# A fused attention and mixture-of-experts block on one core: heads normalised two groups at a time, variances on 64 partitions, row numbers copied from a table on GpSimd, and a shorter layer-norm chain

## The chip, the core and the metric

One core of one Trainium2 chip runs the whole program. The metric is the device time of one execution in microseconds. The engines are PE (TensorE, its weight loads shown as PEld), DVE (VectorE), ACT (ScalarE), POOL (GpSimd) and SP (SyncE, which issues most of the transfers). Each executes its own instructions in the order in which they were written, and waits on semaphores that the others count up.

## The reference

The input is 16 batches of 256 tokens of width 128. Cut to what matters:

```python
x = x + attention(layernorm(x))          # 16 heads of width d = 8, per batch of 256 tokens
#   q_c = q - mean(q), k_c = k - mean(k)             (over the 8 of a head)
#   logits = q_c . k_c / d  +  q_var * k_var / d      (q_var = sum(q_c**2) / (d - 1), k_var likewise)
#   out = softmax(logits) @ v, heads side by side, @ Wo.T
x = x + moe(layernorm(x))                # 8 experts, top 2 of a router, plus a shared expert
#   weights of the two experts from softmax(x @ Wg); each expert silu(x @ W1 + b1) @ W2 + b2
```

## The kernel before

The program has an attention phase, a shared expert, a routed-expert phase and a short final sum. The change touches the attention phase, which runs as a software pipeline of iterations i, one for each of 16 batches plus a lead and a tail. Each iteration works on several batches at once: the scores of batch i, the exponentials of batch i - 1 (and the end of i - 2), the output of batch i - 2, the second layer norm and the router of batch i - 3, and the scatter of batch i - 4. An iteration has eight units u = 0 to 7, and the order within a unit is written out by hand for each engine.

In a unit, PE issues two score matmuls (L689, one for each half q of the tokens; called S1 here). DVE takes the row maxima of each from PSUM (L942), and S1 of the next unit may overwrite a half only when its maximum is taken. Then PE issues the transposed scores of the batch before (L702, called ST), ACT takes their exponentials (L499), and in every second unit PE multiplies the probabilities with v (L714, called PV), which ACT copies to `oT` (L514). The maxima of a batch go back into the scores: DVE splits them in two bf16 parts (L954, L958), PE transposes them in unit 0 (L672), ACT copies them to `mT` (L504), SP sends them with two transfers into `qa` (L350), and ST of unit 2 waits for those transfers.

Between these, single steps are hung into the units of PE through `step_a` and `step_b`:

- `heads_out` (L578) transposes `oT` of one group of four heads into one of three spare PSUM banks (`MISC`, L231), and `normalise` (L777) on DVE takes the reciprocals of the denominators (L783) and multiplies (L789). It does so for group 1 in unit 0, group 2 in unit 1, group 3 in unit 3, and for group 0 in unit 7 of the iteration before. `misc` (L570) makes PE wait until the last reader of a bank is done; v of a batch (L623, unit 2) uses the bank of groups 1 and 2.
- The variances of the next batch are two matmuls of 16 columns (L594, L595) in unit 1, one for q and one for k, side by side in 512 columns of 16 partitions. ACT takes the high bf16 part (L485), DVE the low one (L905), SP sends both to DRAM (L357, L358).
- In unit 4 PE transposes the normalised rows `xrow` of batch i - 3 (L603, called X2T here), then in unit 5 multiplies with the router's weights (L610).

The rows come from POOL, in `rows_of_tokens` (L396): when DVE has written a first guess of one over the standard deviation (L827, called y0; it stands in unit 1 behind the first maximum), POOL runs a chain of 14 small steps (three Newton rounds L401 to L404, then L405 and L406), each waiting for the one before through a semaphore, then writes `xrow` (L411), copies `x2` (L414), copies the router's results of another batch (L426, L427), and issues four scatters (L434). The row number at the end of each row is written by DVE (L832), which keeps a running copy of the numbers in `idrun` and adds to it (L834).

Of the kernel before, what the change touches and what calls it, by code (L numbers as in the profile page):

```python
# [33 lines left out]
P = 128  # L34
# [6 lines left out]
HG = H // G  # L41
UNITS = H // 2
# [26 lines left out]
_COLS = [("ident", P), ("centre", P), ("centre_q", P), ("ind_q", H), ("ind_k", H), ("tri", P),  # L69
         ("iota8", NE), ("region", NE), ("ids", QT * TOPK), ("steps", NS), ("lower", NE * NE), ("tiles", TILES),  # L70
# [7 lines left out]
def constants():  # L78
# [9 lines left out]
    ind = (np.arange(P)[:, None] // D == np.arange(H)[None, :]).astype(np.float32)  # L88
# [8 lines left out]
    q, k = np.arange(QT)[None, :, None], np.arange(TOPK)[None, None, :]  # L97
    put("ids", (TOPK * (NT * np.arange(P)[:, None, None] + q) + k).reshape(P, QT * TOPK))
# [48 lines left out]
def block_kernel(nc, x, Wq, Wk, Wv, Wo, Wg, W1, b1, W2, b2, Ws1, bs1, Ws2, bs2, consts, out):  # L147
    ctx = ExitStack()
    with ctx:
# [24 lines left out]
        def con(name, rows=P):  # L174
# [22 lines left out]
        var_hi, var_lo = sb("var_hi", [H, 2, S], BF16), sb("var_lo", [H, 2, S], BF16)  # L197
# [8 lines left out]
        rden = sb("rden", [P, G, QT, HG])  # L206
# [4 lines left out]
        ve2, y2, t2, nmr2 = sb("ve2", [P, QT]), sb("y2", [P, QT]), sb("t2", [P, QT]), sb("nmr2", [P, QT])  # L211
        xrow = [sb(f"xrow{i}", [P, QT, TOPK, XW]) for i in range(2)]
        idrun = sb("idrun", [P, QT * TOPK])
# [17 lines left out]
        MISC = dict(OTT1=0, MT=1, VAR=2, OTT2=0, V=0, OTT3=2, T=0, X2T=1, QK=0, RT=1, ONT=2, WO=0, OTT0=1, POS=2)  # L231
# [5 lines left out]
            wo_ps x2_r x2c y0_r n2c xrow_r x2keep id_r idc x2t_ps x2nT_r xkeep rt_ps lg_r rtc v8_r keep_r taken_r pos_ps pos_r posc slot_r  # L237
# [46 lines left out]
        with nc.Block() as block:  # L284
            @block.sync
            def _(sp):
# [47 lines left out]
                def iteration(i, par):  # L334
# [18 lines left out]
                    if has(i, -1):  # L353
                        sp.wait_ge(s["var_lo_r"], b + 1)
                        for side, dram, hi, lo in ((0, dq, 0, 2), (1, dk, 1, 0)):
                            rows = dram[nxt][:, 3 * D:3 * D + 3, :]
                            sp.dma_start(rows[:, hi:hi + 2, :], var_hi[:, side, :].unsqueeze(1).to_broadcast([H, 2, S])).then_inc(s["rows_out"], 16)  # L357
                            sp.dma_start(rows[:, lo, :], var_lo[:, side, :]).then_inc(s["rows_out"], 16)  # L358
# [9 lines left out]
            def _(pool):  # L368
# [364 lines left out]
            def _(dve):  # L733
# [177 lines left out]
                def iteration(i, par):  # L911
# [36 lines left out]
                    if has(i, 0):  # L948
# [6 lines left out]
                        if late:  # L955
                            late.pop(0)()
# [385 lines left out]
```

## Time and profile before

| what | value |
|---|---|
| time, median of 3 runs | 582.35 us (582.03 to 582.72) |
| the profiled execution, its own time | 585.09 us |
| its span in the profile | 583.2 us |
| PE busy | 494.9 us (85%) |
| DVE busy | 388.0 us (67%) |
| ACT busy | 321.6 us (55%) |
| POOL busy | 270.8 us (46%) |

The span is counted from the first to the last recorded instruction of the profiled execution. The ends of matmuls are modelled, so a stretch of PE is best read from the starts of its instructions. A number in brackets at the end of a line of a timeline is the idle time of the engine just before, and what ended it.

### The profile page before, as it was taken

The numbers are of one execution on the slowest core, as the hardware profiler recorded it, in microseconds if no ns is written. First come the engines' busy times: TensorE is split into PE (matmuls) and PEld (weight loads), VectorE is DVE, ScalarE is ACT, GpSimd is POOL, SyncE is SP. The second block draws the span as 40 slices with busy tenths as digits, with TensorE's granted clock in tenths as the row PEclk, the third lists the DMA queues.
The fourth block names the chain that finished last, engine by engine and source line by source line (L and its number), as shares of the span: only waits on it lengthen the run. The fifth ranks groups of instructions, "written<-read, shape, count | busy, mean of one in ns | idle before, by whom it ended". The sixth has DMA issues, their size and how long they took to land.

```text
span 583.2 us, 14658 instructions
## 1 busy us (share of the span) xinstructions
PE 494.9 (85%) x4178; PEld 349.9 (60%) x4178; DVE 388.0 (67%) x1257; ACT 321.6 (55%) x727; POOL 270.8 (46%) x526
## 2 busy tenths in 40 slices
PE   3667999999889999999899877998899999999900
PEld 2222455555555555555555444987699999999900
DVE  5558776787788778777877745457565655556346
ACT  1213777667766676767676667353345444454533
POOL 4445303445644563455435545253025666666620
PEclk9987999999999999999999999898899999999965
DMA  8272331342222212221232100002302222222157
GB/s 260 61 223 54 99 89 42 88 119 68 57 58 77 72 46 62 73 71 42 72 82 59 35 12 15 20 10 84 85 22 81 67 75 81 70 77 68 45 173 259
DMA packets 63100, 45.94 MB, mean 79 GB/s; under 512 B 8787, under 2 KB 58555, under 8 KB 63052
## 3 DMA queue, kind: packets, MB, share of 16 engines
q1 hardware_dynamic: 58508, 36.92, 22.5%
q0 software_dynamic: 4544, 8.44, 4.4%
q8 instruction: 23, 0.38, 0.3%
q14 instruction: 25, 0.20, 0.1%
HBM read 25.19 MB, written 20.78 MB: 79 GB/s over the span
## 4 chain that ended last, share of the span: by engine, by line
PE 41%; issue 22%; POOL 16%; DVE 9%; DMA 5%; SPq 3%; POOLq 2%; ACT 1%; DVEq 0%; ACTq 0%
PE ps L1090 15%; PE ps L1079 4%; PE ps L1080 4%; PE ps L1081 4%; PE ps L714 3%; POOL xrows L434 3%; DVE negmax L942 3%; PE ps L689 3%; PE ps L702 2%; POOL t L401 2%; POOL y L404 2%; POOL t L403 2%; POOL t L402 2%; DMA ka<-dk 1%; DMA xs<-L_attn_x 1%
## 5 line engine op out<-in xcount | busy, mean ns | idle before, releaser
L942 DVE TENSOR_REDUCE negmax<-ps 128x2 f32<-128x512 f32 x256 | 171.4, 680 | 69.8 <-PE ps L689 67.3
L499 ACT ACTIVATE probs<-ps 128x512 f32<-128x512 f32 x256 | 138.6, 595 | 46.4 <-PE ps L702 46.0
L689 PE MATMUL ps<-ka,qa 128*128 128x512 bf16 x256 | 89.0, 396 | 17.4 <-DVE negmax L942 9.9
L702 PE MATMUL ps<-qa,ka 128*128 128x256 bf16 x512 | 79.3, 274 | 6.6 <-DMA qa<-mT 6.0
L434 POOL DMA_INDIRECT xrows<-xrow,slot x64 | 63.7, 996 | 20.5 <-issue 20.5
L714 PE MATMUL ps<-probs,vx 128*32 128x256 f32 x1024 | 69.5, 385 | 0.0
L1310 POOL DMA_INDIRECT orows<-vx,probs x40 | 42.1, 1053 | 51.3 <-DVE vx L1248 41.2
L702 PEld LDWEIGHTS ps<-qa,ka 128*128 128x128 bf16 x512 | 45.2, 100 | 31.1 <-ACT probs L499 12.2
L401 POOL TENSOR_TENSOR t<-y 128x2 f32<-128x2 f32 x48 | 9.7, 202 | 111.4 <-DVE y L827 105.7
L689 PEld LDWEIGHTS ps<-ka,qa 128*128 128x128 bf16 x256 | 24.1, 98 | 55.0 <-DVE negmax L942 40.2
L1310 POOL DMA_INDIRECT orows<-vx,ka x38 | 39.8, 1046 | 21.4 <-DVE vx L1248 13.3
L714 PEld LDWEIGHTS ps<-probs,vx 128*32 128x32 f32 x1024 | 29.5, 109 | 19.4 <-issue 10.1
L514 ACT ACTIVATE oT<-ps 128x256 f32<-128x256 f32 x64 | 24.1, 377 | 10.2 <-PE ps L714 8.8
L1148 ACT ACTIVATE fill<-ps,probs 128x256 f32<-128x256 f32 x40 | 15.7, 474 | 21.7 <-PE ps L1090 21.7
L583 PE MATMUL ps<-cst,oT 128*128 128x128 f32 x128 | 24.7, 275 | 1.9 <-DVE on L789 1.2
L393 POOL TENSOR_TENSOR xn<-xs,y 128x256 f32<-128x256 f32 (+1 forms) x16 | 10.0, 624 | 33.8 <-PE ps L630 17.8
L1148 ACT ACTIVATE fill<-ps,ka 128x256 f32<-128x256 f32 x40 | 15.7, 474 | 17.8 <-PE ps L1090 17.8
L1148 ACT ACTIVATE hid<-ps,probs 128x256 f32<-128x256 f32 x40 | 15.7, 474 | 17.5 <-PE ps L1090 17.5
L1079 PE MATMUL ps<-xT,probs 128*128 128x256 bf16 x80 | 22.4, 280 | 2.5 <-DVE xT L1180 2.5
L1148 ACT ACTIVATE hid<-ps,ka 128x256 f32<-128x256 f32 x36 | 14.1, 474 | 15.7 <-PE ps L1090 15.7
L1080 PE MATMUL ps<-xT,probs 128*128 128x256 bf16 x80 | 22.4, 280 | 0.0
L1081 PE MATMUL ps<-xT,probs 128*128 128x256 bf16 x80 | 22.4, 280 | 0.0
(206 smaller groups left out, 1130.7 us busy)
## 6 DMA issues: line engine op xcount, KB each, us to landing
qa<-dq SPq DMA_DIRECT2D x32, 128.0 KB, 2.1
ka<-dk SPq DMA_DIRECT2D x128, 32.0 KB, 1.9
probs<-xrows SPq DMA_DIRECT2D x20, 129.0 KB, 2.2
ka<-xrows SPq DMA_DIRECT2D x19, 129.0 KB, 2.2
dq<-qk_parts SPq DMA_DIRECT2D x16, 128.0 KB, 2.3
dk<-qk_parts SPq DMA_DIRECT2D x16, 128.0 KB, 2.4
w1f<-L_ffn_W SPq DMA_DIRECT2D x1, 2048.0 KB, 9.0
records<-L_ffn_W SPq DMA_DIRECT2D x8, 256.0 KB, 3.3
```

The lines of the kernel that those rows point to most:

```text
L434: nc.gpsimd.indirect_dma_start(out=xrows, out_offset=bass.IndirectOffsetOnAxis(ap=slot[par][:, n:n + 1], axis=0), in_=xrow[par][:, q, k, : ...
L499: nc.scalar.activation(probs[g % 2][:, 2 * (k % 2) + a, :, :].rearrange("p q t -> p (q t)"), ps_st[a], ACT.Exp).then_inc(s["exp_r"], 1)
L689: nc.tensor.matmul(ps_s1[q][:, :, :], qa[par][:, g, q * P:(q + 1) * P], ka[par][:, g, j:j + 2, :], start=True, stop=True).then_inc(s["s1_p ...
L702: last = nc.tensor.matmul(ps_st[a][:, q * S:(q + 1) * S], ka[bp][:, g, j, q * P:(q + 1) * P], qa[bp][:, g, :], start=True, stop=True)
L714: last = nc.tensor.matmul(ps_pv[ROWS * j:ROWS * (j + 1), 0:S], vx[bp][:, q, HG * g + j, :], probs[g % 2][:, j, q, :], start=q == 0, stop=q ...
L942: nc.vector.tensor_reduce(negmax[:, q, 2 * u:2 * u + 2], ps_s1[q], AX.X, ALU.max, negate=True).then_inc(s["max_r"], 1)
L1079: nc.tensor.matmul(ps_h[m % 2][:, f, :], high[:, at], xT[m][:, 0, :], start=True, stop=False)
L1080: nc.tensor.matmul(ps_h[m % 2][:, f, :], high[:, at], xT[m][:, 1, :], start=False, stop=False)
L1081: last = nc.tensor.matmul(ps_h[m % 2][:, f, :], low[:, at], xT[m][:, 0, :], start=False, stop=True)
L1090: last = nc.tensor.matmul(ps_y[y][:, q, :], hid[m % 2][:, f, q * P:(q + 1) * P], w[:, REC_W2 + f * E:REC_W2 + (f + 1) * E], start=f == 0, ...
L1148: last = nc.scalar.activation(hid[m % 2][:, f, :], ps_h[m % 2][:, f, :], ACT.Silu, bias=w[:, REC_B1 + f:REC_B1 + f + 1])
L1310: nc.gpsimd.indirect_dma_start(out=orows, out_offset=bass.IndirectOffsetOnAxis(ap=xg[j][:, q, E:XW].bitcast(I32), axis=0), in_=yb[j][:, q, ...
```

## The change

- Groups of heads go two by two: `heads_out` makes four transposes into a whole bank, for groups 0 and 1 in unit 0 and for groups 2 and 3 in unit 3, and `normalise` takes one reciprocal and one product for each pair. The steps in unit 7 and unit 1 are gone, and so are the DVE steps at the iteration's end and in unit 2.
- The variance matmuls use 32 columns each (the table's other 16 columns are zeros), at the column positions 0 and 32 of the array. q lies in partitions 0 to 31 and k in 32 to 63 of the same 256 columns, so that ACT's and DVE's steps take 64 partitions x 256 rather than 16 x 512.
- The row numbers of all batches stand in the table of constants. POOL copies four columns into `xrow`, and DVE's two instructions for it and their semaphores are gone. The table grows from 686 to 782 columns.
- POOL's chain: -mean and -variance/2 are made first, as one step of two instructions. A Newton round is two steps rather than four; each step is a pair of `tensor_scalar` instructions on one column (one for each half of the tokens) that take one or two operands per partition from memory. A last product ends it: 8 waited steps, 15 instructions, where there were 14 and 14.

```diff
-_COLS = [..., ("ind_q", H), ("ind_k", H), ..., ("ids", QT * TOPK), ...]
+_COLS = [..., ("ind_q", ROWS), ("ind_k", ROWS), ..., ("ids", (NT + 2) * TOPK), ...]
-        MISC = dict(OTT1=0, MT=1, VAR=2, OTT2=0, V=0, OTT3=2, T=0, X2T=1, QK=0, RT=1, ONT=2, WO=0, OTT0=1, POS=2)
+        MISC = dict(OTT0=0, MT=1, VAR=2, V=0, OTT1=2, T=0, X2T=1, QK=0, RT=1, ONT=2, WO=0, POS=2)
                 def rows_of_tokens(b, par):
-                    pool.wait_ge(s["y0_r"], b + 1)
-                    c = Chain(pool, s["n2c"], 14, b, s["passed"])
+                    wait_apart(pool, s["passed"], (s["y0_r"], b + 1))
+                    c = Chain(pool, s["n2c"], 8, b, s["passed"])
+                    nc.gpsimd.tensor_scalar(nm2[:, :], mv2[:, :, 0], -1.0, 0.0, ALU.mult, ALU.add)
+                    c(nc.gpsimd.tensor_scalar(h2[:, :], ve2[:, :], -0.5, 0.0, ALU.mult, ALU.add))
                     for _ in range(3):
-                        c(nc.gpsimd.tensor_tensor(t2[:, :], y2[:, :], y2[:, :], ALU.mult))
-                        c(nc.gpsimd.tensor_tensor(t2[:, :], t2[:, :], ve2[:, :], ALU.mult))
-                        c(nc.gpsimd.tensor_scalar(t2[:, :], t2[:, :], -0.5, 1.5, ALU.mult, ALU.add))
-                        c(nc.gpsimd.tensor_tensor(y2[:, :], y2[:, :], t2[:, :], ALU.mult))
-                    c(nc.gpsimd.tensor_tensor(t2[:, :], mv2[:, :, 0], y2[:, :], ALU.mult))
-                    c(nc.gpsimd.tensor_scalar(nmr2[:, :], t2[:, :], -1.0, 0.0, ALU.mult, ALU.add))
+                        for q in range(QT):
+                            y = y2[:, q:q + 1]
+                            last = nc.gpsimd.tensor_scalar(t2[:, q:q + 1], y, y, h2[:, q:q + 1], ALU.mult, ALU.mult)
+                        c(last)
+                        for q in range(QT):
+                            y = y2[:, q:q + 1]
+                            last = nc.gpsimd.tensor_scalar(y, t2[:, q:q + 1], 1.5, y, ALU.add, ALU.mult)
+                        c(last)
+                    c(nc.gpsimd.tensor_tensor(nmr2[:, :], nm2[:, :], y2[:, :], ALU.mult))
                     c.done()
                     wait_apart(pool, s["passed"], (s["scat"], 16 * QT * TOPK * (b - 1)))
+                    n = QT * TOPK
+                    nc.gpsimd.tensor_copy(xrow[par][:, :, :, E:].bitcast(I32)..., con("ids")[:, bass.ds(n * b, n)].unsqueeze(2))
...
-                def heads_out(b, g):
-                    pe.wait_ge(s["ot_r"], G * b + g + 1)
-                    bank = misc(f"OTT{g}", "on_r", G * b + g + 1)
+                def heads_out(b, h):
+                    pe.wait_ge(s["ot_r"], G * b + GP * (h + 1))
+                    bank = misc(f"OTT{h}", "on_r", 2 * b + h + 1)
                     for q in range(QT):
-                        last = nc.tensor.transpose(bank[:, q * P:(q + 1) * P], oT[:, g, q * P:(q + 1) * P], con("ident"))
+                        for n in range(GP):
+                            at = slice((q * GP + n) * P, (q * GP + n + 1) * P)
+                            last = nc.tensor.transpose(bank[:, at], oT[:, GP * h + n, q * P:(q + 1) * P], con("ident"))
...
-                        nc.tensor.matmul(bank[0:H, 0:S], con("ind_q"), qk_sq[:, 0, :], start=True, stop=True)
-                        nc.tensor.matmul(bank[0:H, S:2 * S], con("ind_k"), qk_sq[:, 1, :], start=True, stop=True).then_inc(s["var_ps"], 1)
+                        nc.tensor.matmul(bank[0:ROWS, 0:S], con("ind_q"), qk_sq[:, 0, :], start=True, stop=True, tile_position=(0, 0))
+                        nc.tensor.matmul(bank[ROWS:2 * ROWS, 0:S], con("ind_k"), qk_sq[:, 1, :], start=True, stop=True,
+                                         tile_position=(0, ROWS)).then_inc(s["var_ps"], 1)
...
-                    def numbers():
-                        wait(dve, s["scat"], 16 * QT * TOPK * (b - 1))
-                        wait(dve, s["idc"], b)
-                        nc.vector.tensor_copy(xrow[par]..., idrun[:, :].unsqueeze(2)).then_inc(s["id_r"], 1)
-                        dve.wait_ge(s["id_r"], b + 1)
-                        nc.vector.tensor_scalar(idrun[:, :], idrun[:, :], float(TOPK * QT), None, ALU.add).then_inc(s["idc"], 1)
...
-                        put(normalise(i - 2, 1), (0, 1), (1, 0))
-                        put(normalise(i - 2, 2), (2, 0), (2, 1))
-                        put(normalise(i - 2, 3), (3, 1), (4, 0))
+                        put(normalise(i - 2, 0), (0, 1), (1, 0))
+                        put(normalise(i - 2, 1), (3, 1), (4, 0))
```

## Rows read from the trace of the kernel before

**Rows 1.** By stretch: its us; busy us (count) of PE, PEld, DVE, ACT, POOL; clock:

```profile
94.78:291.48 196.70, 181.13 (x1591) 105.86 (x1591) 154.02 (x542) 136.31 (x290) 95.83 (x255) 1.00 0.25 68
364.35:368.30 3.95, 3.95 (x23) 3.70 (x21) 0.00 (x0) 0.08 (x1) 3.04 (x4) 0.57 0.17 50
```

**Rows 2.** Timeline of PE (start us, us, line, op, shapes, count, idle before), one iteration:

```profile
235.26 0.59 PE L689 MATMUL ps<-ka,qa 128*128 128x512 bf16 x2
241.74 0.39 PE L689 MATMUL ps<-ka,qa 128*128 128x512 bf16 x1 [0.52 <-DVE negmax L942]
241.96 0.38 PE L583 MATMUL ps<-cst,oT 128*128 128x128 f32 x2
242.18 0.60 PE L702 MATMUL ps<-qa,ka 128*128 128x256 bf16 x4
244.65 0.60 PE L594 MATMUL ps<-qk_sq,cst 128*16 128x256 f32 x2
245.62 0.61 PE L702 MATMUL ps<-qa,ka 128*128 128x256 bf16 x4
247.20 0.61 PE L702 MATMUL ps<-qa,ka 128*128 128x256 bf16 x4 [0.32 <-DMA qa<-mT]
249.00 0.68 PE L623 MATMUL ps<-wvT,xnT 128*128 128x128 f32 x4 [0.20 <-DVE on L789]
249.52 0.59 PE L689 MATMUL ps<-ka,qa 128*128 128x512 bf16 x2
250.83 0.85 PE L689 MATMUL ps<-ka,qa 128*128 128x512 bf16 x2
252.12 0.44 PE L603 MATMUL ps<-cst,xrow 128*128 128x128 f32 x2 [0.44 <-POOL xrow L411]
254.89 0.59 PE L689 MATMUL ps<-ka,qa 128*128 128x512 bf16 x2
```

**Rows 3.** Timeline of DVE in the same iteration:

```profile
249.94 1.29 DVE L942 TENSOR_REDUCE negmax<-ps 128x2 f32<-128x512 f32 x2 [1.08 <-PE ps L689]
```

**Rows 4.** Timelines of ACT and SP in the same iteration:

```profile
242.60 1.08 ACT L499 ACTIVATE probs<-ps 128x512 f32<-128x512 f32 x2 [0.89 <-PE ps L702]
243.57 1.00 ACT L504 ACTIVATE mT<-ps 8x1024 bf16<-8x1024 bf16 x1
244.59 1.18 SPq L350 DMA_DIRECT2D qa<-mT  x2
```

**Rows 5.** Who waited for whom, the span and from 336 us: total us, times, longest:

```profile
PE ps L603 <- POOL xrow L411: 9.0, 16, 2.0
PE ps L603 <- POOL xrow L411: 3.5, 3, 2.0
PE ps L702 <- DMA qa<-mT: 6.0, 15, 1.6
```

**Rows 6.** Timeline of POOL in the same iteration:

```profile
245.48 0.19 POOL L401 TENSOR_TENSOR t<-y 128x2 f32<-128x2 f32 x1 [5.63 <-DVE y L827]
250.97 1.09 POOL L411 TENSOR_SCALAR xrow<-x,y,nmr 128x256 f32<-128x256 f32 x2 [0.37 <-POOL nmr L406]
251.51 0.55 POOL L411 TENSOR_SCALAR xrow<-x,y,nmr 128x256 f32<-128x256 f32 x1
252.01 0.39 POOL L414 COPY xs<-x 128x256 f32 x1
252.35 0.19 POOL L426 COPY logits<-lg 128x16 f32 x1
252.49 0.19 POOL L427 COPY top<-v 128x16 f32 x1
```

**Rows 7.** Timeline of PE after the last scores:

```profile
363.31 0.44 PE L603 MATMUL ps<-cst,xrow 128*128 128x128 f32 x2 [2.02 <-POOL xrow L411]
```

**Rows 8.** DMA issues (KB each, median us to landing):

```profile
xs<-L_attn_x SPq DMA_DIRECT2D x1, 1792.0 KB, 8.3
```

**Rows 9.** The page's granted clock in 40 slices (tenths):

```profile
PEclk9987999999999999999999999898899999999965
```

More of the change, by code:

```diff
@@ L41 @@
 HG = H // G
+GP = G // 2
 UNITS = H // 2
@@ L66 @@
 MAGIC = float(0x5F3759DF)
-_COLS = [("ident", P), ("centre", P), ("centre_q", P), ("ind_q", H), ("ind_k", H), ("tri", P),
-         ("iota8", NE), ("region", NE), ("ids", QT * TOPK), ("steps", NS), ("lower", NE * NE), ("tiles", TILES),
+_COLS = [("ident", P), ("centre", P), ("centre_q", P), ("ind_q", ROWS), ("ind_k", ROWS), ("tri", P),
+         ("iota8", NE), ("region", NE), ("ids", (NT + 2) * TOPK), ("steps", NS), ("lower", NE * NE), ("tiles", TILES),
          ("part", TQ)]
@@ L96, in constants @@
     put("region", np.arange(NE)[None, :] * REGION)
-    q, k = np.arange(QT)[None, :, None], np.arange(TOPK)[None, None, :]
-    put("ids", (TOPK * (NT * np.arange(P)[:, None, None] + q) + k).reshape(P, QT * TOPK))
+    put("ids", TOPK * NT * np.arange(P)[:, None] + np.arange((NT + 2) * TOPK)[None, :])
     put("steps", np.arange(NS)[None, :] * TT)
@@ L484, in iteration @@
                             wait(act, s["rows_out"], ROWS_OUT * b)
-                            nc.scalar.activation(var_hi[:, :, :], mi["VAR"][0:H, :].rearrange("p (a t) -> p a t", a=2), ACT.Copy).then_inc(s["var_hi_r"], 1)
+                            nc.scalar.activation(var_hi[:, :], mi["VAR"][0:2 * ROWS, 0:S], ACT.Copy).then_inc(s["var_hi_r"], 1)
                         if u == 4 and has(i, 3):
@@ L512, in iteration @@
                             act.wait_ge(s["pv_ps"], G * b + g + 1)
-                            wait(act, s["ott_ps"], G * (b - 1) + g + 1)
+                            wait(act, s["ott_ps"], GP * (b - 1) + g // GP + 1)
                             nc.scalar.activation(oT[:, g, :], ps_pv[:, 0:S], ACT.Copy).then_inc(s["ot_r"], 1)
@@ L611, in step_a @@
                         last.then_inc(s["rt_ps"], 1)
-                    if u == 7 and has(i, 1):
-                        heads_out(i - 1, 0)
                 def step_b(i, par, u):
-                    if u == 1 and has(i, 2):
-                        heads_out(i - 2, 2)
                     if u == 2 and has(i, 0):
@@ L922, in iteration @@
                         _, _, *rest = statistics(i - 3, 1 - par, taken_before=2)
-                        put(rest, (0, 0), (0, 1), (1, 0), (4, 1))
+                        put(rest, (0, 0), (0, 1), (1, 0))
                         put(route(i - 3), (5, 0), (5, 1), (6, 0), (6, 0), (6, 1), (6, 1))
@@ L946, in iteration @@
                             shared(n)
-                    late = list(normalise(i - 1, 0)) if has(i, 1) else []
                     if has(i, 0):
@@ L954, in iteration @@
                         c.count(nc.vector.tensor_copy(m_parts[:, :, :, 0, :], neg))
-                        if late:
-                            late.pop(0)()
                         c.ready()
                         nc.vector.tensor_tensor(m_parts[:, :, :, 1, :], neg, m_parts[:, :, :, 0, :], ALU.subtract).then_inc(s["m_r"], 1)
-                    for work in late:
-                        work()
                     if has(i, 2):
```

55 lines of the change are left out of this document (28 added, 27 removed).

## The prediction

> **What bounds the kernel now.** Begin with the busy time by stretch: over the ten iterations from one X2T at 94.78 to another at 291.48 us PE is busy for 181 of 196.7 us at full granted clock, DVE for 154 and POOL for 96 [rows 1]. An iteration takes 19.67 us. PE is the nearest to a bound, but its ends are modelled, so I read one iteration from the starts on PE's timeline [rows 2]. It falls into two halves. From S1 of unit 5 (235.26) to the second S1 of the next unit 0 (241.74), 6.48 us, PE waits for DVE: the row at 241.74 stood idle for a maximum. From there to the next S1 of unit 5 (254.89), 13.15 us, PE is ahead of DVE for most of the time, and three waits interrupt it. Together that is 19.63 us. The change takes no instruction out of the DVE half between those two S1: the router, the residual and the maxima stay. All that counts is the PE half.
>
> Its three waits are these [rows 2]: ST of unit 2 (247.20) for the maxima's transfer, v (249.00) for DVE's product of heads, and X2T (252.12) for POOL's rows. Over the span X2T waited all 16 times, 9.0 us in modelled gaps, and ST of unit 2 waited 15 times [rows 5].
>
> **The change part by part.** I take the second S1 of unit 0 as the start and follow PE.
>
> *Transposes.* A pair takes 0.22 us (241.96 to 242.18 [rows 2]). The pair that leaves unit 7 lay in the DVE half and gives nothing. Unit 0 gets two more, ahead of its ST. This is on the path to the wait in unit 2: ST of unit 0, two exponentials on ACT (242.60), `mT` behind them (243.57), SP's two transfers (244.59), ST of unit 2 at 247.20 [rows 2, 4]. All of it moves 0.22 us later.
>
> *Variances.* The four passes take 0.97 us (244.65 to 245.62 [rows 2]). Two column positions working at once would halve that, so it is between 0 and -0.49 us for PE; the pair of transposes that leaves unit 1 frees 0.22 more. Both lie ahead of ST of unit 2, and that is set by the transfer. PE only waits longer there, so I take 0. The shorter ACT and DVE steps lie before the same wait and give 0 too. If the transfer did not set that ST, the 0.49 would count (a rival, below). ST of unit 2 moves by +0.22.
>
> *v.* It now waits for the product of groups 0 and 1, made a whole unit earlier on DVE. The 0.20 us goes [rows 2].
>
> *Unit 3* gets two more transposes, 0.22. S1 of unit 3 starts at 249.52; its two maxima run from 249.94 for 1.29 us [rows 3], to 251.23; the second S1 of unit 4 can start only then, at about 251.30 (250.83 + 0.85, less the 0.39 of one such matmul). PE was free for it at 251.05. The 0.22 fits into that wait. Without that cover it would cost 0.22.
>
> *X2T* could start 0.22 after 251.30, at 251.52, and starts at 252.12: 0.60 us of wait, which POOL ended. With the +0.22 and -0.20 above, PE could gain at most 0.58 an iteration. Next late there is DVE's second maximum of unit 3.
>
> *POOL's chain* decides how much of this comes. Before, 14 steps take 5.49 us from the first (245.48) to `xrow` (250.97), 0.39 each [rows 6]. The new chain has seven pairs and a single step, and then the copy of the numbers. A small POOL instruction follows another without a wait after 0.14 us (252.35 to 252.49), so a pair is 0.53 if operands taken from memory are free. Lower bound: 7 x 0.53 + 0.39 + 0.14 = 4.24, a saving of 1.25. Twelve of the 15 instructions take one or two operands per partition from memory, and the only such instruction before is `xrow`'s. One `xrow` follows another after 0.54 us, a copy follows it after 0.50, and a copy of as many elements is followed after 0.34 [rows 6]. If all of the 0.16 and the 0.04 is the price of the operands, each instruction costs 0.20 more: 4.24 + 12 x 0.20 = 6.64, which is 1.15 longer than now. I take 0.05 each: entering such an instruction costs 0.04 more than entering a copy, which is where reads ahead of the body would show, and the 0.16 I put down to the second arithmetic operation on 256 elements, which a column of one does not have. So 4.24 + 0.60 = 4.84, 0.65 saved.
>
> The chain begins with y0, which is behind the first maximum of unit 1 and so behind unit 0: between 0 and 0.22 later. I take 0.12, since the transposes of the maxima no longer wait for a product. X2T then comes 0.65 - 0.12 = 0.53 earlier, inside the 0.58. POOL's later steps (copy, scatters, next layer norm) follow the chain and come earlier with it; POOL idled 5.63 us before y0 [rows 6], which covers the copy it takes over. DVE's two removed instructions and its fewer reciprocals and products lie where DVE waits for PE: 0.
>
> *Sum.* X2T meets scores in 13 iterations (batches 0 to 12): 13 x -0.53 = -6.9. The last three waits total 3.5 us, the longest 2.0 [rows 5]; the chain lies bare there: -0.65, -0.65 and about -0.5, -1.8. Behind the longest (X2T at 363.31 [rows 7]) the granted clock is 0.57 for 3.95 us, so mostly at the lower of its levels, 1.2 rather than 2.4 GHz [rows 1]: 3.95 x 0.43 = 1.7 us lost. A wait of 1.6 us for `mT`'s transfer [rows 5] left the clock at full in the slices up to 350 us [rows 9]; the wait of 2.0 would become 1.4, so I count the fall as gone, -1.7. The larger table moves 96 x 4 x 128 bytes = 49 KB ahead of the tokens, whose 1792 KB take 8.3 us [rows 8]: +0.2. Together -10.2 us on the profiled execution's 585.09, so 574.9. The runs' median is 0.47% lower than that execution, so 572.2 there.
>
> **Rivals.** *Operands are dear on POOL (slower).* The place is the 12 instructions with operands from memory; the price is 0.16 each, all that `xrow` takes beyond a copy. The chain is 4.24 + 1.92 = 6.16, 0.67 longer; X2T comes 0.67 + 0.12 = 0.79 later in 13 iterations, +10.3, and 0.67 in three more, +2.0; with +0.2 the profiled execution takes 597.6, the median 594.8. It decides from 0.094 us an instruction (1.25 - 12 x 0.094 = 0.12). For it: no small instruction of that kind is in the trace, and 0.16 is what the one large row shows. Against it: a small two-operand product lasts 0.19 like a small one-operand copy (245.48 against 252.35 [rows 6]), so a second read in an instruction is not dear.
> On this the Trainium skill has a rule, GPSIMD Engine Reference, section 7 (Performance pitfalls for Q7 kernels): many small read commands cost about 102 cycles each and don't overlap with the one before. At the page's 1.2 GHz two reads would be an estimate of 0.17 us an instruction, which would give this rival's sum, about 595; the equal 0.19 of the two small rows speaks against it, the 0.16 of `xrow` for it, and no run here has yet shown it on one column.
>
> *The chain is about as long as now.* At 0.09 an instruction 0.17 is saved: 13 x -0.05, three times -0.17 and +0.2 make -1.0; the fall of the clock stays. 584.1, so 581.4.
>
> *The transfer does not set ST of unit 2.* If exponentials and `mT` start as early as before in spite of the two transposes, or the transfers land sooner, the variances count. 0.49 more in 13 iterations, -6.4: 565.8. Against it: that row stood idle for the transfer in 15 iterations [rows 5], and the change puts work ahead of it. That the two column positions might run one after the other would cost nothing, as long as this wait is there.
>
> **How the numbers follow.** Forecast (0 to 0.07 an instruction) 0.50, from 570.5 to 577.5: with free operands the 0.58 binds (13 x -0.58 = -7.5, and -2.7 in the tail), with 0.07 the chain saves 0.41 (13 x -0.29, three times -0.41, the fall of the clock stays). As long as now, 0.18, 577.5 to 584. Dear operands 0.22, 584 to 602. Transfer not binding 0.10, 563 to 569. The predicted time is 572.2. The range from 566 to 586 leaves out half of the last case and most of the third, under 0.2 together. A difference of 0.2%, 1.2 us, is about what a measurement of this kernel can tell from none. Faster: 0.50 + 0.10 + 0.08 of the second case = 0.68; within 0.2%: the other 0.10; slower 0.22.
>
> **What would show it.** On POOL, 15 small instructions from y0 to `nmr` in 4.7 us or less and pairs 0.2 us apart; over 5.5 the forecast is wrong. PE should stand idle for X2T less than 0.1 us by gaps, v not at all, and the gap ahead of ST of unit 2 should grow from 0.32 to some 1.2 us; its start should be 5.7 us after the second S1 of unit 0 (now 5.46). The variances should take about 0.5 us. The iteration should be 19.1 us, and the clock should stay at full at 364 us. If X2T's wait is gone and the iteration is still 19.6, my cycle of two halves is wrong.

## The result and the profile after

The changed kernel takes 602.21 us (601.61 to 602.80), the kernel before, run beside it, 582.54: a ratio of 1.0338, with a 95% interval of 1.0310 to 1.0365. It is slower by 19.7 us, and the prediction of 572.2 us (566 to 586) is wrong in sign. The profiled execution took 602.6 us with a span of 600.8 (before 585.09 and 583.2).

Who waited for whom in the kernel after (total us, times, longest) tells the place at once:

```profile
PE ps L614 <- POOL xrow L419: 24.7, 16, 3.0
PE ps L708 <- DMA qa<-mT: 11.6, 16, 2.1
```

X2T, now L614, waits 24.7 us for POOL's rows where it waited 9.0, and transposed scores wait 11.6 us for the maxima's transfer where they waited 6.0 [rows 5]. A wait of v for DVE is no longer in the list. The stretch from the first X2T to the eleventh:

```profile
98.04:304.51 206.47, 173.78 (x1565) 104.18 (x1590) 148.20 (x480) 134.34 (x290) 111.20 (x275) 1.00 0.24 65
```

Ten iterations take 206.47 us, 20.65 each, where they took 19.67 [rows 1]. POOL is busy for 111 us, 15 more; no other engine's busy time grew. The timeline of POOL in one iteration of the kernel after (start us, us, line, op, shapes, count, idle before):

```profile
255.93 0.19 POOL L401 TENSOR_SCALAR nm<-mv 128x2 f32<-128x2 f32 x1 [5.96 <-DVE y L833]
256.08 0.19 POOL L402 TENSOR_SCALAR h<-ve 128x2 f32<-128x2 f32 x1
256.49 0.66 POOL L406 TENSOR_SCALAR t<-y,h 128x1 f32<-128x1 f32 x2 [0.21 <-POOL h L402]
257.36 0.50 POOL L410 TENSOR_SCALAR y<-t,y 128x1 f32<-128x1 f32 x2 [0.21 <-POOL t L406]
258.07 0.66 POOL L406 TENSOR_SCALAR t<-y,h 128x1 f32<-128x1 f32 x2 [0.21 <-POOL y L410]
...
261.22 0.20 POOL L412 TENSOR_TENSOR nmr<-nm,y 128x2 f32<-128x2 f32 x1 [0.18 <-POOL y L410]
261.83 0.19 POOL L417 CAST xrow<-cst 128x4 int32 x1 [0.42 <-POOL nmr L412]
262.01 1.09 POOL L419 TENSOR_SCALAR xrow<-x,y,nmr 128x256 f32<-128x256 f32 x2
```

A step with two operands from memory (L406) takes 0.87 us to the next step, one with a single operand (L410) takes 0.71. A round is 1.58 us in two steps; in four it was 1.52 (what the run with two rounds, below, saves by leaving one out). The step of two instructions with constants (L401, L402) takes 0.56. From the first instruction to `xrow` it is 6.08 us, where it was 5.49 [rows 6].

The same iteration on PE, after:

```profile
251.85 0.39 PE L695 MATMUL ps<-ka,qa 128*128 128x512 bf16 x1 [0.20 <-DVE negmax L941]
252.07 0.60 PE L593 MATMUL ps<-cst,oT 128*128 128x128 f32 x4
252.51 0.60 PE L708 MATMUL ps<-qa,ka 128*128 128x256 bf16 x4
...
254.98 0.40 PE L604 MATMUL ps<-qk_sq,cst 128*32 128x256 f32 x1
254.99 0.40 PE L605 MATMUL ps<-qk_sq,cst 128*32 128x256 f32 x1
...
255.54 0.61 PE L708 MATMUL ps<-qa,ka 128*128 128x256 bf16 x4
...
257.53 0.61 PE L708 MATMUL ps<-qa,ka 128*128 128x256 bf16 x4 [0.56 <-DMA qa<-mT]
...
259.06 0.71 PE L629 MATMUL ps<-wvT,xnT 128*128 128x128 f32 x4
...
263.16 0.44 PE L614 MATMUL ps<-cst,xrow 128*128 128x128 f32 x2 [1.39 <-POOL xrow L419]
```

and y0 on DVE, before and then after:

```profile
245.24 0.16 DVE L827 TENSOR_SCALAR y<-t 128x2 int32<-128x2 int32 x1
255.57 0.16 DVE L833 TENSOR_SCALAR y<-t 128x2 int32<-128x2 int32 x1
```

Count from the second S1 of unit 0 (251.85). X2T starts 11.31 us later; before it was 252.12 - 241.74 = 10.38 [rows 2]. The 0.93 us are 0.34 by which POOL's first instruction comes later (255.93 - 251.85 = 4.08, before 245.48 - 241.74 = 3.74 [rows 2, 6]), of which 0.22 are y0's (255.57 - 251.85 = 3.72, before 245.24 - 241.74 = 3.50), and 0.59 of chain. The other parts of the iteration came out nearly as forecast: v waits for nothing, the variances take 0.56 us (254.98 to 255.54), ST of unit 2 starts 5.68 us after that S1. Only the gap ahead of that ST is 0.56 us rather than some 1.2; PE also stood still earlier, 0.16 us at 254.67 and 0.21 at 256.58.

### The profile page after: what moved, and what is told of

The parts are those of the page before. It is cut to its first block, busy times and chain, and to the rows that moved or that the text cites. A ratio compares the mean times of both kernels' runs of the same rounds, so it can differ in the third digit from the quotient of the medians.

```text
span 600.8 us, 14367 instructions
## 1 busy us (share of the span) xinstructions
PE 485.2 (81%) x4142; PEld 350.5 (58%) x4178; DVE 377.1 (63%) x1160; ACT 318.8 (53%) x727; POOL 296.1 (49%) x558
## 4 chain that ended last, share of the span: by engine, by line
PE 43%; issue 15%; DVE 13%; POOL 11%; DMA 8%; SPq 4%; another core or an unknown queue 3%; ACT 2%; DVEq 1%; POOLq 1%; ACTq 0%
PE ps L1084 15%; DVE negmax L941 4%; POOL t L406 4%; PE ps L720 4%; PE ps L1073 4%; PE ps L1075 4%; PE ps L1074 4%; PE ps L708 3%; POOL y L410 3%; PE ps L695 2%; DMA qa<-mT 2%; DMA ka<-dk 2%; DMA xs<-L_attn_x 2%; POOL xrow L419 1%
## 5 line engine op out<-in xcount | busy, mean ns | idle before, releaser
L695 PE MATMUL ps<-ka,qa 128*128 128x512 bf16 x220 | 80.2, 403 | 23.0 <-DVE negmax L941 11.2
L708 PE MATMUL ps<-qa,ka 128*128 128x256 bf16 x512 | 80.1, 276 | 12.0 <-DMA qa<-mT 11.6
L708 PEld LDWEIGHTS ps<-qa,ka 128*128 128x128 bf16 x512 | 46.3, 100 | 35.8 <-ACT probs L507 12.2
L401 POOL TENSOR_SCALAR nm<-mv 128x2 f32<-128x2 f32 x16 | 3.0, 189 | 109.9 <-DVE y L833 98.1
L406 POOL TENSOR_SCALAR t<-y,h 128x1 f32<-128x1 f32 x96 | 33.5, 359 | 10.8 <-POOL y L410 7.4
L410 POOL TENSOR_SCALAR y<-t,y 128x1 f32<-128x1 f32 x96 | 24.5, 268 | 10.5 <-POOL t L406 10.3
L614 PE MATMUL ps<-cst,xrow 128*128 128x128 f32 x32 | 7.0, 301 | 24.7 <-POOL xrow L419 24.7
L1073 PE MATMUL ps<-xT,probs 128*128 128x256 bf16 x80 | 22.4, 280 | 3.0 <-DVE xT L1174 3.0
L1183 DVE TENSOR_TENSOR ysh<-ps,records 128x256 f32<-128x256 f32 x16 | 6.8, 423 | 28.6 <-PE ps L1084 28.5
```

Source lines behind the costliest of these rows:

```text
L406: last = nc.gpsimd.tensor_scalar(t2[:, q:q + 1], y, y, h2[:, q:q + 1], ALU.mult, ALU.mult)
L410: last = nc.gpsimd.tensor_scalar(y, t2[:, q:q + 1], 1.5, y, ALU.add, ALU.mult)
L695: nc.tensor.matmul(ps_s1[q][:, :, :], qa[par][:, g, q * P:(q + 1) * P], ka[par][:, g, j:j + 2, :], start=True, stop=True).then_inc(s["s1_p ...
L708: last = nc.tensor.matmul(ps_st[a][:, q * S:(q + 1) * S], ka[bp][:, g, j, q * P:(q + 1) * P], qa[bp][:, g, :], start=True, stop=True)
L1073: nc.tensor.matmul(ps_h[m % 2][:, f, :], high[:, at], xT[m][:, 0, :], start=True, stop=False)
```

## The experiments

All times stand beside runs of the kernel before on the same chip. The last four columns are means over the ten iterations from the second X2T to the twelfth of each kernel's timeline, in us; the first is the sum of the others. X2T and "first step" are starts.

| kernel | time (lowest to highest) | ratio, 95% interval | iteration | X2T to first step | first step to `xrow` | `xrow` to X2T |
|---|---|---|---|---|---|---|
| before | 581.83 to 582.62 (medians of the four sets) | | 19.68 | 13.03 | 5.50 | 1.15 |
| after | 602.21 (601.61 to 602.80) | 1.0338 (1.0310 to 1.0365) | 20.67 | 13.35 | 6.17 | 1.15 |
| after, constants for operands | 573.81 (572.22 to 575.44) | 0.9863 (0.9834 to 0.9893) | 19.10 | 13.31 | 4.56 | 1.23 |
| after, old chain | 589.56 (588.39 to 590.09) | 1.0119 (1.0094 to 1.0144) | 20.16 | 13.32 | 5.69 | 1.15 |
| before, new chain | 592.60 (590.95 to 593.55) | 1.0168 (1.0142 to 1.0195) | 20.33 | 13.30 | 5.89 | 1.15 |
| before, pairs | 585.03 (583.88 to 587.91) | 1.0053 (1.0034 to 1.0072) | 19.85 | 13.20 | 5.50 | 1.15 |
| before, variances | 584.53 (582.71 to 586.80) | 1.0031 (1.0015 to 1.0046) | 19.82 | 13.16 | 5.51 | 1.15 |
| before, row numbers | 585.22 (581.67 to 586.90) | 1.0045 (1.0024 to 1.0066) | 19.86 | 13.02 | 5.69 | 1.15 |
| before, two rounds | 569.08 (567.64 to 571.37) | 0.9786 (0.9753 to 0.9820) | 19.01 | 12.94 | 3.98 | 2.09 |
| before, chain with factors | 576.59 (575.01 to 576.85) | 0.9894 (0.9863 to 0.9925) | 19.24 | 13.10 | 4.97 | 1.16 |
| variances, matmuls twice | 581.40 (578.10 to 584.47) | 0.9977 (0.9945 to 1.0009) | 19.68 | 13.04 | 5.50 | 1.15 |
| before, factors and side steps | 572.39 (569.41 to 574.48) | 0.9806 (0.9739 to 0.9873) | 19.08 | 13.02 | 4.30 | 1.76 |
| the same with pairs | 571.40 (568.63 to 572.68) | 0.9790 (0.9724 to 0.9856) | 18.97 | 13.11 | 4.30 | 1.56 |

The last column is the thing to look at first. No kernel has a mean below 1.15. At 1.15 X2T follows `xrow` as fast as it can, so y0 and POOL's chain behind it set the iteration; above, something else does in at least some of the iterations.

**Is it the operands?** The theory: operands per partition from memory make the 12 instructions dear. The rival: the other parts of the change cost as much.

```diff
-                            last = nc.gpsimd.tensor_scalar(t2[:, q:q + 1], y, y, h2[:, q:q + 1], ALU.mult, ALU.mult)
+                            last = nc.gpsimd.tensor_scalar(t2[:, q:q + 1], y, 1.0, 1.0, ALU.mult, ALU.mult)
...
-                            last = nc.gpsimd.tensor_scalar(y, t2[:, q:q + 1], 1.5, y, ALU.add, ALU.mult)
+                            last = nc.gpsimd.tensor_scalar(y, t2[:, q:q + 1], 0.0, 1.0, ALU.add, ALU.mult)
```

> The changed kernel, with constants in place of the twelve instructions' operands from memory: the first guess of the scale stays unrefined, the three Newton rounds are left out of the arithmetic, while the steps, waits and instruction count stay. Theory (each operand from memory costs POOL about 0.08 us, and the chain sets when the transposes of the rows start): the chain falls from 6.24 to about 4.3 us, PE no longer waits for the rows, the iteration is 19.0 to 19.2 us, and the time is 570 to 577 us. Rival (what the change does to PE and to the numbers' copy costs the time, and the operands little): 592 to 600 us.

It took 573.81 us: 28.4 us less than the change, with the same instructions, steps and waits. The groups by line of the kernel after (count, busy us, mean ns of one, idle before):

```profile
L406 POOL TENSOR_SCALAR t<-y,h 128x1 f32<-128x1 f32 x96 | 33.5, 359 | 10.8 <-POOL y L410 7.4 <-POOL h L402 3.4
L410 POOL TENSOR_SCALAR y<-t,y 128x1 f32<-128x1 f32 x96 | 24.5, 268 | 10.5 <-POOL t L406 10.3 <-issue 0.2
```

of the kernel with constants, and its wait for the rows:

```profile
L410 POOL TENSOR_SCALAR y<-t 128x1 f32<-128x1 f32 x96 | 16.8, 196 | 9.6 <-POOL t L406 9.4 <-issue 0.2
L406 POOL TENSOR_SCALAR t<-y 128x1 f32<-128x1 f32 x96 | 16.7, 195 | 9.7 <-POOL y L410 6.7 <-POOL h L402 3.0
PE ps L614 <- POOL xrow L419: 1.6, 2, 1.4
```

195 ns with no operand from memory, 268 with one, 359 with two: 0.07 to 0.09 us for each. The wait for the rows falls from 24.7 us to 1.6. The price of the operands is what turned the gain into a loss. Once they are gone the iteration is 19.10, where 19.1 was forecast. That agreement confirms the limit of 0.58 and not the sizes of the other terms: the chain is 0.94 shorter than before and begins 0.28 later, so X2T could have come 0.66 earlier, and it came 0.58 earlier.

**The chain alone.** The kernel before with `rows_of_tokens`' new chain and nothing else.

```diff
-                    c = Chain(pool, s["n2c"], 14, b, s["passed"])
+                    c = Chain(pool, s["n2c"], 8, b, s["passed"])
...
```

> The kernel before with POOL's new chain alone. Theory: the chain is about 0.6 us longer than the 14 steps, which delays the transposes of the rows by as much in 13 iterations and three more times behind them: +8 to +11 us, 591 to 594 us. Rival (the other parts cost the time): 582 to 586 us.

592.60 us, +10.0: half of the loss. `xrow` comes 0.39 later by the chain, and the first instruction follows y0 after 0.36 us where it followed after 0.24, since a wait of its own now stands ahead of it.

**Everything but the chain.**

```diff
-                    c = Chain(pool, s["n2c"], 8, b, s["passed"])
+                    c = Chain(pool, s["n2c"], 14, b, s["passed"])
...
```

> The changed kernel with POOL's old chain of 14 steps. Theory: what is left is the delay of the first guess by the two transposes in unit 0 (0.22 us), the numbers' copy on POOL (0.25) and a slower start of the program: 0.4 to 0.6 us an iteration, 588 to 593 us. Rival (the operands carry all of the loss): 580 to 584 us. If the other parts carry all of it: 600 us or more.

589.56, +7.0. So the other parts cost too, and more than the prediction had for them: its own terms for y0 (0.12), the copy (0.14) and the table (0.2) add up to 13 x 0.26 + 3 x 0.14 + 0.2 = 4.0 when the chain is the old one. Each alone:

**Pairs alone.**

```diff
-                def heads_out(b, g):
+                def heads_out(b, h):
...
```

> The kernel before with the heads normalised in pairs alone. Theory: the two more transposes in unit 0 make the first guess and so the rows 0.2 us later in 13 iterations, the wait of v goes but is taken up by the wait for the rows: +2 to +3.5 us, 584.5 to 586 us. Rival (fewer DVE instructions and no wait of v shorten the iteration): 578 to 581 us.

585.03, +2.4. The chain's first step comes 0.18 us later, most of the 0.22 by which two more transposes push unit 1 and with it y0. v's wait is gone and nothing is won by it: X2T still waits for POOL.

**Variances alone.**

```diff
-                        nc.tensor.matmul(bank[0:H, 0:S], con("ind_q"), ...)
+                        nc.tensor.matmul(bank[0:ROWS, 0:S], con("ind_q"), ..., tile_position=(0, 0))
...
```

> The kernel before with one part of the change alone: variances as two matmuls of 32 columns at two column positions, 64 partitions. Theory (hidden): the four passes take 0.56 us instead of 0.97, but unit 2's transposed scores wait for the maxima's transfer either way, so the iteration stays at 19.67 us and the time at 582.6 (581.5 to 583.8). Rival (not hidden): 0.4 us less in 13 iterations, 577. Rival (the late rise of TensorE's clock in the changed kernel, at 59 us rather than 55, comes with this part): 583.5 to 585, with the first batch's X2T about 1.8 us later than before.

584.53, +1.9, where the prediction had 0. The largest piece that the profile shows is in the start. Two windows (us from the start; busy us and count of PE, PEld, DVE, ACT, POOL; granted clock) of the kernel before:

```profile
50.00:55.00 5.00, 4.60 (x19) 1.72 (x20) 3.36 (x7) 1.60 (x2) 1.15 (x2) 0.62 0.07 19
55.00:60.00 5.00, 4.79 (x41) 2.84 (x39) 3.63 (x6) 4.19 (x10) 2.46 (x4) 1.00 0.20 51
```

and of this one:

```profile
50.00:55.00 5.00, 3.95 (x16) 1.26 (x16) 3.96 (x8) 1.39 (x2) 1.45 (x2) 0.50 0.03 7
55.00:60.00 5.00, 4.95 (x20) 3.32 (x21) 2.33 (x4) 2.89 (x7) 0.70 (x2) 0.51 0.23 60
```

TensorE stays at the lower of its two levels, 1.2 rather than 2.4 GHz, until 59.9 us, and the first X2T comes at 97.05 instead of 94.78. PE's rows show the price. In the kernel before:

```profile
54.74 0.61 PE L702 MATMUL ps<-qa,ka 128*128 128x256 bf16 x4 [0.30 <-DMA qa<-mT]
57.71 0.66 PE L702 MATMUL ps<-qa,ka 128*128 128x256 bf16 x4
```

The same two ST start at 55.05 and 59.72 in this kernel (the first is shown below, the second is the last line of these):

```profile
58.86 1.06 PE L690 MATMUL ps<-ka,qa 128*128 128x512 bf16 x2
59.72 0.68 PE L703 MATMUL ps<-qa,ka 128*128 128x256 bf16 x4
```

It is 0.31 us late at the first and 2.01 at the second, with no wait of PE between: 1.70 us are lost while the clock is at its lower level. The change and the three kernels made from it or with these matmuls (constants, old chain, this one) show 0.51 to 0.58 from 55 to 60 us; the eight kernels with the old matmuls, before among them, show 1.00.

Its mean iteration is also 0.14 longer, but that is no steady cost. One of the ten takes 20.39 us, since a single S1 waits for another transfer, that of k:

```profile
126.29 0.61 PE L690 MATMUL ps<-ka,qa 128*128 128x512 bf16 x2 [1.23 <-DMA ka<-dk]
```

The other nine take 19.75 on average. The chain alone (1.55 us at 126.66) and the kernel with the old chain (1.64 at 167.94) have such a wait too, and the chain alone has one in its start (1.41 at 58.87): its first X2T comes at 96.61, late although the granted clock is 1.00 from 55 to 60 us. So a late start is not always the clock's. What holds this transfer up was not found; each of these is one profiled execution.

**Variances, matmuls twice.** In the kernel before PE is busy without a gap from 50.10 on, and the clock rises at about 53.8. With the new variances there is no rise before a wait for the transfer ahead of the first ST breaks that stretch:

```profile
53.32 1.03 PE L690 MATMUL ps<-ka,qa 128*128 128x512 bf16 x2
55.05 1.04 PE L703 MATMUL ps<-qa,ka 128*128 128x256 bf16 x4 [0.70 <-DMA qa<-mT]
```

```diff
+                        for n in range(2):
+                            nc.tensor.matmul(bank[0:ROWS, 0:S], con("ind_q"), ..., tile_position=(0, 0))
+                            last = nc.tensor.matmul(bank[ROWS:2 * ROWS, 0:S], con("ind_k"), ..., tile_position=(0, ROWS))
+                        last.then_inc(s["var_ps"], 1)
```

> The kernel with the variances on 64 partitions alone, with its matmuls issued twice (the second set overwrites the first). Question: why does TensorE's clock rise at about 54 us in the kernels with the old variance matmuls and only at 59 to 60 us in the four with the new ones? Theory: in the old ones PE is busy without a gap from the transposed maxima at 50.1 us on, and the clock rises in that stretch; the shorter new matmuls end the stretch before the rise, and a wait of 0.70 for the maxima's transfer breaks it. With the matmuls twice PE stays busy to that transfer, so the granted clock should be near 1.00 from 55 to 60 us (0.51 with them once), the first X2T at 94.8 to 95.5 (97.05 with them once), the time 582.3 to 583.6. Rival (the column positions themselves or ACT's and DVE's shape of these steps do it): 0.5 there, X2T at 97, 584.5.

The two windows of this kernel:

```profile
50.00:55.00 5.00, 4.66 (x21) 1.65 (x22) 3.11 (x6) 1.39 (x2) 1.39 (x2) 0.50 0.03 8
55.00:60.00 5.00, 4.49 (x39) 2.94 (x39) 3.90 (x7) 3.92 (x9) 2.00 (x4) 0.88 0.25 63
```

The first ST of this kernel stands without a wait:

```profile
54.98 1.04 PE L705 MATMUL ps<-qa,ka 128*128 128x256 bf16 x4
```

The gap is gone, the clock rises at about 56.2, the first X2T is at 95.38, and the time is 581.40, with 581.83 for the kernel before beside it: by the interval the same. More work is not slower than less, so neither the column positions nor the new shapes cost the 1.9. It goes away together with the gap and the late rise of the clock, which fits the theory. One thing is left open: the clock fell at about 47.0 us in the kernel before, at 49.6 with the new matmuls and at 49.4 with them twice. The last two fell together, so between them it is the gap, or the work missing in it, that delayed the rise from 56.2 to 59.9; why the fall came later than before was not tested.

**Row numbers alone.**

```diff
+                    nc.gpsimd.tensor_copy(xrow[par][:, :, :, E:]..., con("ids")[:, bass.ds(n * b, n)].unsqueeze(2))
...
```

> The kernel before with one part of the change alone: row numbers copied by POOL from the larger table, DVE's two instructions gone. Theory: the copy stands between the chain and xrow, and X2T waits for xrow, so the iteration grows by 0.2 to 0.25 us: 13 x 0.22 + 3 x 0.22 in the tail = 3.5, and the larger table holds up the start by 0.5 to 0.75: 586 to 587.5. If the clock's late rise comes with the later start, 1.5 to 2 more: up to 589. Rival (the copy is hidden, as DVE's was): only the start, 583.3.

585.22, +2.6, a little under the 586 to 587.5 that was expected: the first X2T comes 0.18 later (94.96), not 0.5 to 0.75. POOL in an iteration of this kernel:

```profile
251.85 0.19 POOL L406 TENSOR_SCALAR nmr<-t 128x2 f32<-128x2 f32 x1 [0.20 <-POOL t L405]
252.46 0.19 POOL L411 CAST xrow<-cst 128x4 int32 x1 [0.42 <-POOL nmr L406]
252.63 1.09 POOL L413 TENSOR_SCALAR xrow<-x,y,nmr 128x256 f32<-128x256 f32 x2
```

The copy stands between `nmr` and `xrow` and adds 0.19 us to the chain on average. The two instructions that DVE is rid of gain nothing here: from X2T to the first step it is 13.02 us for 13.03.

The parts alone sum to 10.0 + 2.4 + 1.9 + 2.6 = 16.9; together they cost 19.7. The three without the chain agree with their sum (7.0 and 6.9); the chain on top of them costs 12.6, not 10.0. Each of these differences is uncertain by 0.9 to 1.6 us by its interval, so the 2.8 between the two sums is no more than the noise of the five together. In the profiles part of it lies behind the last X2T, in work that the change doesn't touch: 194.5 us of span in the change, 191.5 with the old chain. In their granted clocks by slice, after and then with the old chain:

```profile
PEclk9996999999999999999999999897989999999965
```

```profile
PEclk9986999999999999999999999999999999999975
```

Slices 28 and 30 of 40 are lower in the first (0.79 and 0.89 of the full clock). The kernel before has such slices too, 28 and 29 [rows 9], and takes 194.2 us there. What lowers them was not found, and each is one profiled execution.

**How much could a shorter chain give?**

```diff
-                    c = Chain(pool, s["n2c"], 14, b, s["passed"])
-                    for _ in range(3):
+                    c = Chain(pool, s["n2c"], 10, b, s["passed"])
+                    for _ in range(2):
```

> The kernel before with two Newton rounds for three: 10 steps of 14 on POOL, 4 x 0.39 = 1.56 us less (the result differs by some 5 parts in a million of the scale). Theory of the prediction's cycle: PE can use only about 0.6 us of it before the second maximum of unit 3 is late: iteration 19.07, 13 x -0.6 = -7.8, the tail -3 to -4 with the clock: 570 to 573. Rival (no such limit): 13 x -1.5, 558 to 562. Rival (the chain isn't what sets the iteration): 582.

569.08, just under the 570 to 573 expected. Of the 1.52 us that the chain loses the iteration takes 0.66, and `xrow` now lies 2.09 us ahead of X2T. PE in an iteration:

```profile
253.16 0.39 PE L689 MATMUL ps<-ka,qa 128*128 128x512 bf16 x1 [0.49 <-DVE negmax L942]
...
262.45 0.85 PE L689 MATMUL ps<-ka,qa 128*128 128x512 bf16 x2
263.13 0.38 PE L603 MATMUL ps<-cst,xrow 128*128 128x128 f32 x2
```

X2T follows directly behind the two S1 of unit 4, the second of which is stretched (0.85) by its wait for DVE's maximum. That is the limit that the prediction worked out at 0.58.

**Three rounds without operands from memory.** The chain carries u = -var / 2 x y x y and multiplies it by the square of f = u + 1.5, so that a round has three steps rather than four, with y x f beside one of them, on whole small tiles.

```diff
-                        c(nc.gpsimd.tensor_tensor(t2[:, :], y2[:, :], y2[:, :], ALU.mult))
-                        c(nc.gpsimd.tensor_tensor(t2[:, :], t2[:, :], ve2[:, :], ALU.mult))
-                        c(nc.gpsimd.tensor_scalar(t2[:, :], t2[:, :], -0.5, 1.5, ALU.mult, ALU.add))
-                        c(nc.gpsimd.tensor_tensor(y2[:, :], y2[:, :], t2[:, :], ALU.mult))
+                        c(nc.gpsimd.tensor_scalar(f2[:, :], t2[:, :], 1.5, 1.0, ALU.add, ALU.mult))
+                        nc.gpsimd.tensor_tensor(y2[:, :], y2[:, :], f2[:, :], ALU.mult)
+                        c(nc.gpsimd.tensor_tensor(g2[:, :], f2[:, :], f2[:, :], ALU.mult))
+                        c(nc.gpsimd.tensor_tensor(t2[:, :], t2[:, :], g2[:, :], ALU.mult))
...
```

> The kernel before with its three Newton rounds written otherwise: the chain carries u = -var/2 * y * y and multiplies it by the factor f = u + 1.5 twice, so that a round has three waited steps, with y * f beside f * f, and no operand per partition from memory but whole small tiles: 10 steps, 16 instructions. At 0.39 a step and 0.14 an instruction behind another, 10 x 0.39 + 6 x 0.14 = 4.74 us for 5.49: -0.75. Theory: steps are what costs, instructions behind others are cheap when all their operands stream: the wait for xrow goes, iteration 19.07 to 19.15, 572 to 576. Rival (every instruction costs as much as a step, so 16 for 14 is dearer): 584 to 590.

576.59, just outside the 572 to 576 expected: the chain takes 4.97 where 4.74 was worked out, and X2T still waits for it (1.16), which the theory had as gone. Sixteen instructions in ten steps are shorter than fourteen in fourteen, with no operand per partition.

**The same, side steps in the shadow of waits.** Where that is possible, an instruction that the next step doesn't need goes behind the one that the step waits for; two still go ahead. DVE makes the half of the variance. Against the chain with factors, in short:

```diff
-                        nc.gpsimd.tensor_tensor(y2[:, :], y2[:, :], f2[:, :], ALU.mult)
-                        c(nc.gpsimd.tensor_tensor(g2[:, :], f2[:, :], f2[:, :], ALU.mult))
+                        c.count(nc.gpsimd.tensor_tensor(g2[:, :], f2[:, :], f2[:, :], ALU.mult))
+                        nc.gpsimd.tensor_tensor(y2[:, :], y2[:, :], f2[:, :], ALU.mult)
+                        c.ready()
...
```

> The kernel before with three Newton rounds in ten steps as in the run of the chain with factors, but the side instructions stand behind a step's counted instruction, in the time in which POOL waits for that step anyway, and the half of the variance comes from DVE's instruction that adds epsilon. At 0.39 a step and 0.14 for two side instructions that must go first: 4.2 to 4.4 us from the first step to xrow (5.50 before). Theory (the limit of the iteration is then the second maximum of unit 3): iteration 19.0 to 19.1, as with two rounds, 568.5 to 571.5. Rival (side instructions cost 0.14 each wherever they stand): 4.7 us, iteration 19.1 to 19.2, 572 to 575.

POOL in an iteration of this kernel:

```profile
261.20 0.19 POOL L410 TENSOR_TENSOR g<-f 128x2 f32<-128x2 f32 x1 [0.18 <-POOL f L409]
261.35 0.20 POOL L411 TENSOR_TENSOR y<-y,f 128x2 f32<-128x2 f32 x1
261.57 0.19 POOL L412 TENSOR_TENSOR t<-t,g 128x2 f32<-128x2 f32 x1
261.96 0.19 POOL L413 TENSOR_SCALAR f<-t 128x2 f32<-128x2 f32 x1 [0.20 <-POOL t L412]
262.34 0.20 POOL L414 TENSOR_TENSOR y<-y,f 128x2 f32<-128x2 f32 x1 [0.18 <-POOL f L413]
262.49 0.19 POOL L415 TENSOR_TENSOR g<-f 128x2 f32<-128x2 f32 x1
262.86 0.20 POOL L416 TENSOR_TENSOR t<-t,g 128x2 f32<-128x2 f32 x1 [0.18 <-POOL g L415]
```

Behind the counted instruction (261.20, the one that the next step waits for) the side step costs nothing: the next step starts 0.37 later, as any does. Ahead of it (262.34) it costs 0.15. The chain takes 4.30 us, all three rounds kept, the iteration 19.08, as expected. The time, 572.39, is 1 us above what was expected; the ratio of 0.9806 can't be told from that of two rounds, 0.9786.

**And with pairs.**

```diff
-                def heads_out(b, g):
+                def heads_out(b, h):
...
```

> The same chain with the heads normalised in pairs as well. The prediction's sum gave the pairs 0.20 us an iteration for v's wait that goes, once the chain is out of the way: 13 x -0.2 = -2.6 against the same chain without pairs, 566 to 569. Rival (the iteration is set by the maxima's transfer and by DVE's maxima, and the 0.22 ahead of unit 0's transposed scores takes it back): equal within 1 us. Rival (dearer by what the pairs alone cost in the kernel before, 0.17 an iteration): +2 to +2.5.

571.40, not the 566 to 569 of the theory: 1.0 less than without pairs, inside the spread of either, as the first rival had it. The iteration is 18.97 for 19.08, so the pairs gain 0.11 here where v's wait was to give 0.20. The profiled execution also lost 1.24 us in its start to the transfer of k (S1 at 59.21), so a small gain can't be told from none.

So the kernel before with a shorter chain and nothing else of the change beats both: 569 us with two rounds (whose scale differs by some 5 parts in a million), 572 with three.

## Why the prediction was wrong

**The step that failed: 0.05 us for an instruction with operands from memory.** Constants in place of the operands take the chain from 6.17 to 4.56 us (means of ten iterations): 1.61 for twelve instructions, 0.13 each, where I took 0.05 and where 0.094 decides the sign. The bounds of the chain, 4.24 and 6.64, held the 6.17, and the slower rival with its 0.16 each put it at 6.16. That it came so close is partly luck: it charged 0.16 to the six instructions with one operand as well, which pay 0.07, and left out about as much elsewhere, half of it at the chain's end. I gave this rival 0.22 and ended the range at 586, below its sum. I chose the value near the lower end by three readings, and none of them held.

First, I put the 0.16 by which `xrow` outlasts a copy down to its second arithmetic operation. The trace of before held a row against that. By line, before:

```profile
L402 POOL TENSOR_TENSOR t<-t,ve 128x2 f32<-128x2 f32 x48 | 9.4, 195 | 8.7 <-POOL t L401 8.7
L403 POOL TENSOR_SCALAR t<-t 128x2 f32<-128x2 f32 x48 | 9.3, 194 | 9.5 <-POOL t L402 9.5
```

L403 has two arithmetic operations with constants, L402 one, and they take the same. What `xrow` had and neither these rows nor the copy had was its two operands per partition, and its 0.16 is what two of them cost on one column: 0.359 - 0.195 = 0.164. So size seems not to enter; a second operation on 256 elements was not measured by itself.

Second, I took the 0.04 by which one `xrow` follows another later than a copy follows it (0.54 and 0.50) as the whole price of reads ahead of the body. In these rows an instruction begins before the one ahead of it ends (the copy at 252.01, while `xrow` of 251.51 lasts 0.55 [rows 6]), so the spacing at one edge need not show the price; the measured price of two operands is four times the 0.04.

Third, I held the equal 0.19 of a product of two tiles and of a copy against dear operands. A second tile adds nothing (195 ns), a value per partition 73 to 91 ns: the rows show two kinds of read with two prices, and not why.

The rule of the Trainium skill that stood beside the rival (GPSIMD Engine Reference, section 7, Performance pitfalls for Q7 kernels: about 102 cycles for each small read command, none overlapping) gives 0.085 us a read at the page's clock, an estimate; the rows show 0.07 to 0.09 for each operand, so the trace agrees. Whether such commands are what runs there, no run shows.

**Other terms.** The end of the chain was undersized as well: I gave `nmr` and the copy 0.39 + 0.14, and it is 0.61 from `nmr` to the copy and 0.18 from there to `xrow`. (The mean of 0.39 over 14 steps hid that: before, 13 steps take 0.38 and the last, from `nmr` to `xrow`, 0.56.) With constants the chain takes 4.56, not the lower bound of 4.24; that is mostly this end. In the iteration shown y0 comes 0.22 later, the upper bound, not the 0.12 that I took; and the wait of its own ahead of POOL's first instruction, 0.12, was missing from the sum, although the diff shows it. So X2T comes 0.93 later there, where I had -0.53.

**The tail** was to gain 1.8, and 1.7 more by the clock, and lost 2.25: from the thirteenth X2T to the last it is 406.29 - 344.42 = 61.87, before 389.02 - 329.40 = 59.62. It was sized from the same chain, and the fall of the clock stayed (0.57 from 380.04 to 384.00). With constants the same stretch takes 55.89, 3.73 less than before, and the clock stays at full there: the sum of the two terms, -3.5, came out once the chain was short.

**Variances at 0** held in the iterations (0.56 us; the time goes into the transfer's wait, 6.0 before [rows 5] and 12.2 with the variances alone), and failed at the start, which I hadn't looked at: the same shorter work came with a late rise of the clock and +1.9 us. The table's +0.2 can't be told: SP's first transfer of rows starts between 20.03 and 20.65 us in kernels with the same old table, between 20.47 and 20.88 in the three with the new one.

**What was right.** The cycle of two halves, with the DVE half untouched: from X2T to unit 0's transposes it is 9.47 us before and 9.48 after. The limit of what X2T can gain: 0.58 forecast, 0.58 (constants), 0.60 (side steps) and 0.66 (two rounds) found. ST of unit 2 at 5.7: 5.68. v without a wait. And the rival's sum was near: 597.6 for the profiled execution, which took 602.6. It lacked the rest of y0's delay and the wait of its own (an iteration is 0.99 longer where it had 0.79, 2.6 in 13), and the start: the first X2T comes 98.04 - 94.78 = 3.26 later, 2.27 more than one iteration adds.

## What to carry to other kernels

A chain of tiny steps is not shortened by counting steps: price each instruction by its form, and where the trace lacks the form, ask of the nearest row that has it which of its features no cheaper row shares. When the price of one unknown decides the sign and both its bounds are in the trace, forecast from the row with the same form, not from an argument about why it should be cheaper. Independent small instructions are free behind the one that a step waits for, and cost their spacing ahead of it; and work taken out ahead of a wait can still cost: in this start it opened a gap in the stretch in which TensorE's clock had risen before.

## What the runs showed of the hardware

- On POOL a `tensor_scalar` on 128x1 takes 195 ns with constants, 268 with one operand per partition from memory, 359 with two. A second arithmetic operation adds nothing on 128x2 (194 with two, 195 with one).
- A waited step of a chain on POOL takes 0.37 to 0.39 us; a small instruction behind another without a wait 0.14 to 0.16.
- Two matmuls of 32 columns at column positions 0 and 32 run together: they start 0.01 us apart (254.98 and 254.99), and all four passes take 0.56 us for 0.97.
- At the start less work on PE went with a slower kernel (+1.9 us): a gap of 0.70 us then stood in the stretch of work in which the clock had risen before, and the granted clock from 55 to 60 us was 0.51 instead of 1.00. With the gap filled by issuing the matmuls twice it was 0.88, and the loss was gone.
- In eight of the thirteen profiled executions, the kernel before not among them, an S1 behind 50 us waited one to three times for the transfer of k, 1.0 to 1.6 us each time. One such wait moves a mean over ten iterations by about 0.1 us.
